# Residual rows moved from GpSimd's DMA queue to the two hardware queues, in a two-layer graph kernel

## The chip, the cores and the metric

The kernel runs on one core of a Trainium2 chip. The metric is the device time of one execution in microseconds (us), taken as the median of several runs.

## The reference

The inputs are x (4096 x 128, f32), an adjacency matrix adj (4096 x 4096, f32, 64 MB) and small weights. The output is a 4096 x 128 f32 matrix. Cut to what matters:

```python
h  = relu(layernorm(x))
t  = logmap0(proj(mobius_add(mobius_matvec(W0, h), bias)))      # per node, 4096 x 128
u  = adj @ t                                                    # layer 0: the large product
x1 = x + proj(expmap0(relu(logmap0(proj(expmap0(u))))))
h2 = relu(layernorm(x1))
left, right = context @ W_common.T @ w_left + b_left, context @ W_common.T @ w_right + b_right
logits = leaky_relu(left[:, None] + right[None, :], 0.2), -inf where adj <= 0
out = x1 + relu(softmax(logits) @ h2)                           # layer 1
```

So the whole of adj is read once for the product of layer 0, and its signs are needed again for layer 1.

## The kernel before

The kernel is written by hand, engine by engine: each engine has its own program, and semaphores (`wait_ge`, `then_inc`) are the only order between them.

**Chunks and tiles.** The 4096 output rows are worked on in NC = 8 chunks of 512 rows. A chunk of adj is loaded in 8 tiles g of 1 MB (512 rows by 512 columns), and a tile is 4 blocks k of 128 columns, so a chunk has 32 blocks. Layer 0 is phase 1, layer 1 is phase 2.

**Phase 1.** A tile comes into one of four slots (`loaded`, XSLOTS = 4) in four DMAs of 256 KB, one per 32 partitions: the SP queue issues the two of the LOW half (partitions 0 to 63, line 341), ScalarE's queue the two of the HIGH half (line 716). VectorE transposes each block (line 968, `block_turned`) into one of four `turned` slots; TensorE multiplies it (line 668); ScalarE takes the sign of two blocks at a time into `mask` (line 826, `half_signed`). SP waits for `block_turned` before it fills a slot again. ScalarE issues its HIGH DMAs behind the sign of the tile's last two blocks in program order, after its wait for `block_turned`; the sign need not have ended.

**What is done beside it.** While chunk c is multiplied, the rows of chunk p = c - 1 are finished. VectorE and ScalarE take relu, squares and sums (lines 1071 to 1080); POOL (GpSimd) does `shrink(p)`; ScalarE a tanh; POOL `residual(p)`, whose last instruction (line 534) adds relu_u to `xk`, which holds the rows of x and then those of x1 (`x1_ready`). VectorE takes the statistics of x1 behind blocks 28 and 29 (line 1086), and the variance behind block 30 (lines 1093 and 1095). POOL's `affine(p)` (lines 540 to 542) makes scale and bias of the layernorm, and ScalarE writes h2 from xk (line 804) in chunk c + 1, behind its third sign. Between these POOL does slices of side work (`beside`, lines 452 and 461).

**The x rows.** There is one buffer `xk`. Before the change POOL loads x into it (`load_x`, line 556) and stores x1 from it to the output tensor (`store_x1`, line 549), with four DMAs of 64 KB each: the store right behind `residual(p)`, the next load behind `affine(p)` and more side work, once the store has landed and h2 of the chunk was written (`h2_ready`). The load of chunk 0 stands at the start of the program, the load of chunk 7 at the end of phase 1, and the store of chunk 7 inside phase 2.

**Phase 2.** For chunk 0 of phase 2 VectorE splits adj's mask into two parts per tile (lines 1132, 1178, 1187, 1188), and makes a share of the weighted rows of h2 (line 1156); POOL makes another share (lines 585 to 589) and, in between, `shrink`, `residual` and `store_x1` of chunk 7; TensorE multiplies (line 694) when the parts (`parts_ready`, line 1188) and POOL's share (`rest0_ready`, line 589) are there. Chunks 1 to 7 reuse those rows and are alike. The rows of x1 are read back from the output tensor (line 363) and the final rows stored (line 366) by SP.

Of the kernel before, what the change touches and what calls it, by code (L numbers as in the profile page):

```python
# [44 lines left out]
Q = 32  # L45
NQ = P // Q
L = 4
CH = L * P
XSLOTS = 4
HB = 2  # L50
HALVES = L // HB
TSLOTS = 4
XT_AHEAD = 4
BESIDE = 8
LOW, HIGH = range(NQ // 2), range(NQ // 2, NQ)

MIN_NORM2 = 1e-30
# [20 lines left out]
def bass_two_graph_layers(nc, x, adj, weight, bias, context, w_common, w_left, b_left, w_right, b_right, out):  # L78
    N, D = x.shape
    C = context.shape[1]  # L80
    NK = N // P
    NC = N // CH
    TH = NC * HALVES
# [3 lines left out]
    with ExitStack() as ctx:  # L87
# [14 lines left out]
        xk = sb("xk", [P, L, D], F32)  # L102
# [119 lines left out]
        block_turned, block_multiplied, half_signed = sem("block_turned"), sem("block_multiplied"), sem("half_signed")  # L222
# [24 lines left out]
        xk_loaded, x1_ready, x1_stored = sem("xk_loaded"), sem("x1_ready"), sem("x1_stored")  # L247
# [17 lines left out]
        x_n, out_n = nodes(x), nodes(out)  # L265
# [51 lines left out]
        NG = len(groups)  # L317
        assert NK // L // 2 == L

        block = ctx.enter_context(nc.Block())  # L320


        @block.sync
        def _(sp):
            def load_nodes(t, src, into, blocks):
                for l in range(L):
                    for b in blocks:
                        sp.dma_start(by_l(t, l)[b * Q:(b + 1) * Q], src[l, b]).then_inc(into[l], 16)
            load_nodes(x_in, x_l, x_in_sem, LOW)

            for l in range(L):
                sp.wait_ge(x_in_sem[l], 16 * NQ)

            def load(c):

                for g in range(NC):
                    first_tiles = c == 0 and g < XSLOTS
                    if not first_tiles:
                        sp.wait_ge(block_turned, c * NK + L * (g - XSLOTS + 1))
                    for b in (0, 2, 1, 3) if first_tiles else LOW:  # L340
                        sp.dma_start(loaded[b * Q:(b + 1) * Q, g % XSLOTS], adj_n[c, g, b]).then_inc(
                            adj_in[g % XSLOTS], 16)
                    if c == 0 and g == XSLOTS - 1:
                        load_nodes(cx, cx_l, cx_in, range(NQ))

            def neg_left_row(c, parity):
                sp.dma_start(nl[parity], (nl_dram[c * L:(c + 1) * L] if isinstance(c, int) else
                                          nl_dram[bass.ds(c * L, L)]).rearrange("(a l) p -> a (l p)", a=1)
                             .broadcast_to([P, CH])).then_inc(nl_loaded[parity], 16)

            for c in range(NC):
                load(c)
            sp.wait_ge(nl_stored, 16 * NQ)

            sp.wait_ge(block_turned, NC * NK - (XSLOTS - 1) * L)
            neg_left_row(0, 0)

            def rows_out(p):

                os = pick(out_n, p)  # L360

                for b in range(NQ):
                    sp.dma_start(x1k[b * Q:(b + 1) * Q], os[b]).then_inc(x1_loaded, 16)
                sp.wait_ge(y_ready, p + 1)
                for b in range(NQ):
                    sp.dma_start(os[b], y[b * Q:(b + 1) * Q]).then_inc(out_stored, 16)

            def chunk_of_phase_2(c, parity):
                sp.wait_ge(parts_ready, c * NC - NC)
                neg_left_row(c, parity)  # L370
                rows_out(c - 2)

            sp.wait_ge(x1_ready, NC)
            neg_left_row(1, 1)
            sp.wait_ge(x1_stored, NC * 16 * NQ)
            sp.wait_ge(rest_ready, NK)
            sp.wait_ge(rest0_ready, NC)
            with sp.Fori(1, NC // 2) as pair:
                chunk_of_phase_2(pair * 2, 0)
                chunk_of_phase_2(pair * 2 + 1, 1)  # L380
            rows_out(NC - 2)
            for b in range(NQ):
                sp.dma_start(x1k[b * Q:(b + 1) * Q], out_n[NC - 1, b]).then_inc(x1_loaded, 16)
            for l in range(0, L, 2):
                sp.wait_ge(y_ready, NC + l // 2)
                for b in range(NQ):
                    sp.dma_start(out_n[NC - 1, b][:, l:l + 2], y[b * Q:(b + 1) * Q, l:l + 2]).then_inc(out_stored, 16)
            sp.wait_ge(out_stored, (NC + 1) * 16 * NQ)
# [3 lines left out]
        def _(pool):  # L392
# [150 lines left out]

            POOL_POST = 7

            def store_x1(p):
                pool.wait_ge(x1_ready, p + 1)
                for b in range(NQ):
                    pool.dma_start(out_n[p, b], xk[b * Q:(b + 1) * Q]).then_inc(x1_stored, 16)

            def load_x(p):
                if p:
                    pool.wait_ge(x1_stored, p * (16 * NQ))
                    pool.wait_ge(h2_ready, p)
                for b in range(NQ):
                    pool.dma_start(xk[b * Q:(b + 1) * Q], x_n[p, b]).then_inc(xk_loaded, 16)  # L556

            load_x(0)
            pool.wait_ge(v_copied, 1)
            for l in range(L):  # L560
                pool.wait_ge(cx_in[l], 16 * NQ)
# [3 lines left out]
            for p in range(NC - 1):  # L565
                shrink(p)
                beside(3 * p + 2)
                if p == NC - 2:
                    scaled_weights()
                residual(p)  # L570
                store_x1(p)
                beside(3 * p + 3)
                affine(p)
                beside(3 * p + 4)
                load_x(p + 1)

            pool.wait_ge(weight_cols, 1)
            for g in range(NC):
                ks, place_of = (slice(n * L, n * L + L) for n in (g, (g - 1) % NC))
                scaled, head, rest = h2[:, place_of, :], G[0][:, ks, 0:D], G[0][:, ks, D:2 * D]  # L580
                pool.wait_ge(h2_ready, g + 1)
                if g:
                    pool.wait_ge(rest_ready, g * L)
                weight_0 = s0_col[:, ks].unsqueeze(2).broadcast_to([P, L, D])
                nc.gpsimd.tensor_tensor(scaled, h2[:, ks, :], weight_0, ALU.mult).then_inc(rest0_scaled, 1)
                nc.gpsimd.tensor_tensor(head, h2[:, ks, :], weight_0, ALU.mult).then_inc(head0_ready, 1)
                pool.wait_ge(rest0_scaled, g + 1)
                pool.wait_ge(head0_ready, g + 1)
                nc.gpsimd.tensor_tensor(rest, scaled, head, ALU.subtract).then_inc(rest0_ready, 1)
                if g == 1:  # L590
                    shrink(NC - 1)
                if g == 2:
                    residual(NC - 1)
                    store_x1(NC - 1)
                if g == 4:
                    affine(NC - 1)

# [106 lines left out]
        def _(act):  # L704
# [8 lines left out]
            def load_high(rows, g):  # L713

                for b in HIGH:
                    act.dma_start(loaded[b * Q:(b + 1) * Q, g % XSLOTS], rows[g, b]).then_inc(adj_in[g % XSLOTS], 16)
# [94 lines left out]
            def signs(c, parity):  # L811
                number = isinstance(c, int)
                acc_of[0] = acc[1 - parity]
                steps = {}
                if c >= 1:
                    copy, squares, tanh, _ = post_steps(c - 1)
                    steps = {0: copy, 4: squares, 9: tanh}
                if c >= 2:
                    steps[2] = post_steps(c - 2)[3]
                if c == NC - 1:  # L820
                    steps[7] = exponentials
                mc = mask[:, c] if number else mask[:, bass.ds(c, 1)].rearrange("p o k i -> p (o k) i")
                for half in range(TH):
                    act.wait_ge(block_turned, c * NK + HB * (half + 1))
                    slots = half % HALVES * HB
                    nc.scalar.activation(mc[:, half * HB:(half + 1) * HB, :], turned[:, slots:slots + HB, :],  # L826
                                         ACT.Sign).then_inc(half_signed, 1)
                    if number and c == 0:
                        for k in range(XT_AHEAD + half * HB, min(NK, XT_AHEAD + (half + 1) * HB)):
                            bias_part(k)  # L830
                    if half in steps:
                        steps[half]()
                    if half % HALVES == HALVES - 1:
                        tile = half // HALVES + XSLOTS
                        if tile < NC:
                            load_high(adj_n[c], tile)
                        elif c < NC - 1:
                            load_high(adj_n[c + 1], tile - NC)

            def exponentials():  # L840
                act.wait_ge(exponents_ready, 2)
# [419 lines left out]
```

## Time and profile before

| | |
|---|---|
| median of 3 runs | 609.72 us (608.24 to 611.5) |
| the profiled execution, its own time | 609.72 us |
| its span in the trace | 607.9 us |
| busy: TensorE, VectorE, ScalarE, GpSimd | 82%, 86%, 69%, 45% of the span |
| HBM read, written | 80.02 MB, 4.21 MB |
| phase 1 (product of adj) | about 58 to 317 us of the span |

Times in the trace count from the start of the span. PE is TensorE, DVE is VectorE, ACT is ScalarE, POOL is GpSimd, SP the sync engine; ACTq and SPq are DMA issues. A row of the timeline gives start and duration in us, the engine, the line, the operation and its tiles, how many instructions were merged, and in brackets the idle time before it and what ended it.

### The profile page before, as it was taken

The page shows a single profiled execution, that of the slowest core. Times are in us where ns is not written, and L with a number is a line of the kernel's source. Part 1 is how long each engine was busy: PE and PEld are TensorE (multiplying, and loading weights), DVE is VectorE, ACT ScalarE, POOL GpSimd, SP SyncE. Part 2 cuts the span into 40 slices and gives each one's busy share as a digit, 9 for nine tenths or more (in the row PEclk, how much of TensorE's full clock was granted, in tenths as well). Part 3 has the DMA queues.
Part 4 walks back from the last instruction along what each step waited for, and adds up shares of the span by engine and source line. Part 5 has one row for each costly group of instructions (what it writes and reads, how often), then busy time and mean ns, then how long its engine had stood idle before and what let it go on. Part 6 is the DMA issues. An engine that isn't in the chain of part 4 may idle for free.

```text
span 607.9 us, 8702 instructions
## 1 busy us (share of the span) xinstructions
PE 500.0 (82%) x2695; PEld 317.0 (52%) x2695; DVE 520.0 (86%) x980; ACT 420.8 (69%) x554; POOL 271.0 (45%) x323
## 2 busy tenths in 40 slices
PE   0731999997999979996984667798989899999995
PEld 0620444332444334432422445687878787887874
DVE  3797898878788788865778999999999999999994
ACT  1965886674757466753658773888888888989871
POOL 4840037989698978672448974201011111111100
PEclk9985999999899989997995788999999999999999
DMA  6999899999999999999950100001010101011010
GB/s 156 218 224 185 156 259 292 299 285 293 245 269 297 278 266 268 295 251 206 269 113 17 36 0 17 20 19 37 18 36 18 35 17 35 17 35 35 0 35 17
DMA packets 157181, 84.59 MB, mean 139 GB/s; under 512 B 7344, under 2 KB 155056, under 8 KB 157152
## 3 DMA queue, kind: packets, MB, share of 16 engines
q1 hardware_dynamic: 88768, 47.20, 35.0%
q10 hardware_dynamic: 65968, 32.65, 23.8%
q0 software_dynamic: 2416, 4.41, 2.7%
q8 instruction: 11, 0.18, 0.1%
q14 instruction: 18, 0.15, 0.1%
HBM read 80.02 MB, written 4.21 MB: 139 GB/s over the span
## 4 chain that ended last, share of the span: by engine, by line
DVE 44%; PE 23%; DMA 15%; issue 11%; ACT 3%; ACTq 1%; POOL 1%; DVEq 1%; SPq 0%; POOLq 0%
PE ps L668 19%; DMA room<-in_adj_dram 14%; DVE room L1132 7%; DVE room L1178 5%; DVE mask L1132 5%; DVE room L1188 4%; DVE room L968 4%; DVE mask L1178 4%; PE ps L694 4%; DVE mask L1188 3%; DVE room L1156 2%; DVE h_room L1202 2%; DMA mask<-in_x_dram 1%; DVE room L1187 1%; ACT mask L826 1%
## 5 line engine op out<-in xcount | busy, mean ns | idle before, releaser
L668 PE MATMUL ps<-room 128*128 128x512 f32 x512 | 239.4, 621 | 37.7 <-DVE room L1057 19.7
L968 DVE STREAM_TRANSPOSE room<-room 128x512 f32<-128x512 f32 x256 | 170.5, 694 | 54.7 <-DMA room<-in_adj_dram 34.2
L826 ACT ACTIVATE mask<-room 128x1024 int8<-128x1024 f32 x128 | 133.4, 1053 | 97.4 <-DVE room L968 94.9
L668 PEld LDWEIGHTS ps<-room 128*128 128x128 f32 x512 | 97.0, 197 | 174.4 <-issue 106.3
L694 PE MATMUL ps<-room 128*128 128x258 f16 x1152 | 142.0, 285 | 32.3 <-DVE room L1188 29.1
L694 PEld LDWEIGHTS ps<-room 128*128 128x128 bf16 x1152 | 115.1, 101 | 58.0 <-DVE room L1188 35.0
L694 PE MATMUL ps<-room,mask 128*128 128x258 f16 x896 | 101.2, 273 | 9.5 <-DVE h_room L1202 6.4
L694 PEld LDWEIGHTS ps<-room,mask 128*128 128x128 bf16 x896 | 86.3, 97 | 23.1 <-DVE h_room L1202 8.1
L879 ACT ACTIVATE room<-mask 128x2048 bf16 (+1 forms) x36 | 68.5, 1903 | 17.1 <-PE ps L694 17.0
L603 POOL TENSOR_TENSOR h_room<-h_room 128x512 f32<-128x512 f32 x7 | 9.8, 1407 | 146.4 <-DVE post L1213 146.4
L452 POOL TENSOR_TENSOR mask<-mask,h_room 128x2048 f32<-128x2048 f32 x8 | 36.3, 4538 | 47.4 <-DVE room L1057 47.1
L879 ACT ACTIVATE mask<-mask 128x2048 bf16 (+1 forms) x28 | 53.3, 1902 | 4.7 <-PE ps L694 4.7
L1178 DVE TENSOR_TENSOR room<-room 128x2048 bf16<-128x2048 bf16 x36 | 47.4, 1318 | 2.9 <-ACT room L879 1.9
L461 POOL TENSOR_TENSOR mask<-mask 128x1024 f32<-128x1024 f32 (+6 forms) x56 | 44.9, 803 | 4.0
L911 ACT ACTIVATE h_room<-ps,factors 128x258 f32<-128x258 f32 x32 | 14.0, 472 | 32.9 <-PE ps L694 20.6
L1178 DVE TENSOR_TENSOR mask<-mask 128x2048 bf16<-128x2048 bf16 x28 | 34.7, 1238 | 1.1
L1188 DVE TENSOR_SCALAR room<-room 128x2048 bf16<-128x2048 bf16 x36 | 29.0, 805 | 0.0
L1132 DVE TENSOR_SCALAR room<-room,r_col 128x512 bf16<-128x512 f32 x42 | 27.7, 702 | 0.0
L888 ACT ACTIVATE room<-room,r_col 128x512 bf16<-128x512 f32 x38 | 25.1, 708 | 0.0
L1187 DVE TENSOR_SCALAR room<-room 128x2048 bf16<-128x2048 bf16 x36 | 24.6, 683 | 0.2
L608 POOL TENSOR_TENSOR h_room<-h_room 128x512 f32<-128x512 f32 x7 | 10.2, 1463 | 32.3 <-ACT h_room L904 32.3
L556 POOL DMA_DIRECT2D xk<-in_x_dram x32 | 18.1, 571 | 10.9 <-ACT h_room L804 10.3
(170 smaller groups left out, 563.2 us busy)
## 6 DMA issues: line engine op xcount, KB each, us to landing
room<-in_adj_dram SPq DMA_DIRECT2D x136, 256.0 KB, 8.3
room<-in_adj_dram ACTq DMA_DIRECT2D x120, 256.0 KB, 9.8
mask<-in_L_gnn_context_dram SPq DMA_DIRECT2D x16, 256.0 KB, 11.6
xk<-in_x_dram POOLq DMA_DIRECT2D x32, 64.0 KB, 6.5
out_dram<-xk POOLq DMA_DIRECT2D x32, 64.0 KB, 5.9
h_room<-out_dram SPq DMA_DIRECT2D x32, 64.0 KB, 2.3
out_dram<-h_room SPq DMA_DIRECT2D x28, 64.0 KB, 1.7
mask<-in_x_dram ACTq DMA_DIRECT2D x8, 128.0 KB, 6.3
```

The source lines that it names most:

```text
L452: side(tt(room_of, cx[:, ks, :], v_rows[:, w, :].unsqueeze(1).broadcast_to([P, BESIDE, C]), ALU.mult))
L461: side(tt(dst, room_of[:, :, 0:n], room_of[:, :, n:2 * n], ALU.add))
L668: pe.matmul(acc[parity], xt[:, k, :], turned[:, k % TSLOTS, :], start=(k == 0), stop=(k == NK - 1)).then_inc(block_multiplied, 1)
L694: mm = pe.matmul(ps[:, 2 * t + w, 0:GW], part[slot(c, g)][:, kk, t * P:(t + 1) * P], G[w][:, k, :], start=(k == 0), stop=(k == NK - 1))
L826: nc.scalar.activation(mc[:, half * HB:(half + 1) * HB, :], turned[:, slots:slots + HB, :], ACT.Sign).then_inc(half_signed, 1)
L879: nc.scalar.activation(neg[slot(c, g)], mc[:, g * L:(g + 1) * L, :], ACT.Relu, scale=4.0).then_inc(edges_ready, 1)
L888: ins = nc.scalar.activation(pos[slot(c, g)][:, kk, :], nl[parity], ACT.Sign, scale=-1.0, bias=r_col[:, k:k + 1])
L968: v.transpose(turned[:, k % TSLOTS, :].rearrange("p (l b i) -> p b l i", l=L, b=NQ), loaded[:, g % XSLOTS, :, l * Q:(l + 1) * Q].rearrange ...
L1132: ins = v.tensor_scalar(pos[slot(c, g)][:, kk, :], nl[parity], r_col[:, k:k + 1], -1.0, ALU.is_le, ALU.add)
L1178: v.tensor_tensor(pos_g, pos_g, neg_g, ALU.add).then_inc(coded, 1)
L1187: v.tensor_scalar(neg_g, pos_g, 3.0, None, ALU.is_equal)
L1188: v.tensor_scalar(pos_g, pos_g, 4.0, None, ALU.is_ge).then_inc(parts_ready, 1)
```

## The change

`load_x` and `store_x1` are no longer in POOL's program. They become helpers that take an engine and a set of partition blocks, and are called on SP for the LOW blocks and on ScalarE for the HIGH ones: the store of chunk c - 2 with tile 4 of chunk c, the load of chunk c - 1 behind tile 7 of chunk c. (For p = 0 the load moves from the start of the program to chunk 1.) Behind phase 1, SP alone stores chunk 6 and loads chunk 7, and stores chunk 7 where it used to wait for `x1_ready`. Also, SP's wait before it fills a slot again is now for `half_signed` (the signs of the tile are taken) and no longer for `block_turned`.

```diff
+STORE_AT, LOAD_AT = 4, 7
...
+        def store_x1(eng, p, blocks):
+            eng.wait_ge(x1_ready, p + 1)
+            for b in blocks:
+                eng.dma_start(out_n[p, b], xk[b * Q:(b + 1) * Q]).then_inc(x1_stored, 16)
+
+        def load_x(eng, p, blocks):
+            if p:
+                eng.wait_ge(x1_stored, p * (16 * NQ))
+                eng.wait_ge(h2_ready, p)
+            for b in blocks:
+                eng.dma_start(xk[b * Q:(b + 1) * Q], x_n[p, b]).then_inc(xk_loaded, 16)
...
@@ SP, load(c)
-                        sp.wait_ge(block_turned, c * NK + L * (g - XSLOTS + 1))
+                        sp.wait_ge(half_signed, c * TH + HALVES * (g - XSLOTS + 1))
...
+                    if g == STORE_AT and c >= 2:
+                        store_x1(sp, c - 2, LOW)
+                    if g == LOAD_AT and c >= 1:
+                        load_x(sp, c - 1, LOW)
...
             sp.wait_ge(block_turned, NC * NK - (XSLOTS - 1) * L)
             neg_left_row(0, 0)
+            store_x1(sp, NC - 2, range(NQ))
+            load_x(sp, NC - 1, range(NQ))
...
-            sp.wait_ge(x1_ready, NC)
+            store_x1(sp, NC - 1, range(NQ))
...
@@ POOL
-            load_x(0)
             pool.wait_ge(v_copied, 1)
...
                 residual(p)
-                store_x1(p)
                 beside(3 * p + 3)
                 affine(p)
                 beside(3 * p + 4)
-                load_x(p + 1)
...
                     residual(NC - 1)
-                    store_x1(NC - 1)
...
@@ ScalarE, signs(c), behind the HIGH DMAs of a tile
+                        if tile == STORE_AT and c >= 2:
+                            store_x1(act, c - 2, HIGH)
+                        if tile == LOAD_AT and c >= 1:
+                            load_x(act, c - 1, HIGH)
```

## Rows read from the trace of the kernel before

**Rows 1.** The page: busy time by engine; DMA issues with size and us to landing.
```profile
PE 500.0 (82%) x2695; PEld 317.0 (52%) x2695; DVE 520.0 (86%) x980; ACT 420.8 (69%) x554; POOL 271.0 (45%) x323
...
room<-in_adj_dram SPq DMA_DIRECT2D x136, 256.0 KB, 8.3
room<-in_adj_dram ACTq DMA_DIRECT2D x120, 256.0 KB, 9.8
```

**Rows 2.** Chain of waits in order of time: start, duration, what.
```profile
131.78 11.40 DMA room<-in_adj_dram
...
157.46 20.21 PE ps L668 x48
```

**Rows 3.** Windows: stretch, length, busy us of each engine, clock, DMA share, GB/s.
```profile
58.00:67.00 9.00, 9.00 (x15) 3.81 (x16) 5.85 (x14) 6.45 (x14) 0.00 (x0) 0.68 0.30 71
...
152.00:174.00 22.00, 22.00 (x51) 9.70 (x50) 17.65 (x28) 15.60 (x20) 15.93 (x19) 0.91 1.16 248
...
236.00:246.00 10.00, 9.85 (x23) 4.00 (x22) 8.72 (x20) 4.89 (x5) 9.28 (x11) 1.00 1.20 288
...
272.00:280.00 8.00, 2.74 (x7) 1.19 (x6) 1.53 (x5) 2.00 (x2) 0.59 (x1) 0.92 1.29 144
```

**Rows 4.** ScalarE's timeline at the end of a tile in chunk 4.
```profile
196.56 1.06 ACT L826 ACTIVATE mask<-room 128x1024 int8<-128x1024 f32 x1 [0.94 <-DVE room L968]
196.57 2.79 ACTq L716 DMA_DIRECT2D room<-in_adj_dram  x2
```

**Rows 5.** DMA queues in four windows: 116.4:118.4, 131.4:134, 134:138, 520:521.8.
```profile
q0 software_dynamic: 128, 0.26, 37.2%
...
q0 software_dynamic: 128, 0.26, 39.9%
...
q1 hardware_dynamic: 1151, 0.57, 59.9%
...
q1 hardware_dynamic: 305, 0.14, 37.8%
```

**Rows 6.** Timeline, blocks 28 to 30 of chunks 3 and 4 (VectorE, then POOL).
```profile
176.78 0.71 DVE L968 STREAM_TRANSPOSE room<-room 128x512 f32<-128x512 f32 x1 [0.55 <-DMA room<-in_adj_dram]
...
179.93 1.50 DVE L1095 TENSOR_SCALAR post<-mv 128x4 f32<-128x4 f32 x1
...
211.64 3.67 DVE L1095 TENSOR_SCALAR post<-mv 128x4 f32<-128x4 f32 x1
...
206.89 1.28 POOL L534 TENSOR_TENSOR xk<-relu_u,xk 128x512 f32<-128x512 f32 x1
208.47 2.28 POOL L549 DMA_DIRECT2D out_dram<-xk  x4 [0.29 <-POOL xk L534]
210.76 4.52 POOL L452 TENSOR_TENSOR mask<-mask,h_room 128x2048 f32<-128x2048 f32 x1
```

**Rows 7.** VectorE's timeline at the end of phase 1, behind blocks 28 and 30.
```profile
312.72 0.45 DVE L1086 BATCH_NORM_STATS2 stats<-xk 128x6 f32<-128x128 f32 x2
...
315.23 0.17 DVE L1095 TENSOR_SCALAR post<-mv 128x4 f32<-128x4 f32 x1
```

**Rows 8.** Timeline at the start of phase 2 (VectorE, then POOL).
```profile
322.34 3.56 DVE L1156 SCALAR_TENSOR_TENSOR room<-h_room,factors,room 128x128 f16<-128x128 f32 x4
...
332.51 0.60 DVE L1156 SCALAR_TENSOR_TENSOR room<-h_room,factors,room 128x128 f16<-128x128 f32 x2
...
319.97 2.25 POOL L556 DMA_DIRECT2D xk<-in_x_dram  x4 [2.73 <-ACT h_room L804]
```

**Rows 9.** Timeline at tiles 1 and 3, phase 2's first chunk (VectorE, POOL, TensorE).
```profile
333.64 0.68 DVE L1188 TENSOR_SCALAR room<-room 128x2048 bf16<-128x2048 bf16 x1
...
346.36 3.36 DVE L1188 TENSOR_SCALAR room<-room 128x2048 bf16<-128x2048 bf16 x1
...
344.32 2.78 POOL L549 DMA_DIRECT2D out_dram<-xk  x4 [0.29 <-POOL xk L534]
...
350.84 1.45 PE L694 MATMUL ps<-room 128*128 128x258 f16 x6 [3.19 <-POOL room L589]
```

More of the change, by code:

```diff
@@ L544, in _ @@
             POOL_POST = 7
[L546 to L556, printed above, removed]
-            load_x(0)
             pool.wait_ge(v_copied, 1)
```

## The prediction

> **What bounds the kernel now.** I read the page's busy line first [rows 1]: no engine is full, so one must go by stages. The chain of waits in order of time [rows 2] shows phase 1 as an alternation, of which two pieces stand there: 20 us of TensorE's product, then pieces of 10 to 12 us that are one adj DMA from issue to landing. The windows [rows 3] tell why: once phase 1 is under way the DMA share is 1.16 to 1.20 of the 16 engines, and the rate is 288 GB/s when it is good. A tile of 1.05 MB then takes 3.6 us, and TensorE, busy 9.85 us of 10, needs about as much. DMA and TensorE are in balance; VectorE and ScalarE follow. There is a poorer state too: 248 GB/s in 152:174, at nearly the same DMA share. It begins just after a long stop of VectorE at L1095, an operation on 128x4 that takes 0.17 us when POOL is still [rows 7] and 3.67 us in chunk 4 [rows 6], where it ends with POOL's L452, which began before it; chunk 2 has such a stop too, and both times the poorer state follows for some 20 us. In phase 2 DMA is nearly idle; in its first chunk VectorE is the bound and POOL stops it in the same way [rows 8, 9].
>
> **The change part by part.** The sum is made against the profiled execution, 609.72 us (span 607.9 and 1.8 around it), which is also the median of the runs shown.
>
> (a) SP now waits for the signs. Today both halves of a tile are issued together: the HIGH pair at 196.57, 0.01 us after the sign of 1.06 us began [rows 4]. LOW will start at least 1.06 us later. While two or three tiles are queued, nothing is lost: landing takes 8.3 and 9.8 us [rows 1], some 5 us of it queue. LOW lands 1.5 us ahead of HIGH, which covers the delay too. It costs only where the queues have run nearly empty: at the first tiles (71 GB/s in 58:67) and behind the two long stops at L1095 [rows 3, 6]. Three times 1.06 us for half the bytes is 1.6 us. Bounds: 0, and 3 if the full delay counts each time.
>
> (b) The x rows go through the hardware queues. On q0, a store of 0.26 MB took 37.2% of the engines for 2.0 us, 0.74 us; a load 39.9% of 2.6 us, 1.04 us. On q1 0.26 MB of adj take 59.9% x 4 us x 0.26/0.57, 1.09 us; SP's store of rows in phase 2 took 37.8% of 1.8 us for 0.14 MB, so 1.27 us for 0.26 MB [rows 5]. Loads cost the same; a store costs 0.53 more, divided by the share of 1.2 that runs at once 0.44 us. Six stores: 2.6 us. The load of chunk 0 moves from a quiet place into the loaded stretch: 0.9. Of these 3.5 us a part falls where TensorE and not DMA holds the chain [rows 2]; I put it at a quarter. I take 2.5; bounds 0 and 5.
>
> (c) POOL issues no DMA in phase 1. Per chunk it gains 4 issues at 0.57 behind L534 with 0.29 of waiting, 2.6 us [rows 6], and 2.3 at the load. But the load of x now stands behind tile 7 in both queues, and tile 7 is what VectorE takes at block 28, as soon as it lands. 0.13 MB on each queue at 0.144 MB/us is 0.9 us after the tile; L534 (1.28) can start only then, so `x1_ready` comes about 2.3 us after the tile has landed; today it comes about as the tile lands, and L1086 has no idle time before it [rows 7]. So POOL's L452 starts where it does now, and in the even chunks the stop at L1095 behind it ends where it does now. In the odd chunks L461's shorter pieces are behind it: in chunk 3 the stop ended 4.7 us after tile 7 came (176.78 to 181.43, rows 6); in future L1095 begins 2.3 + 2.8 = 5.1 us after it (2.8 for two transposes, L1086 and L1093, as from 312.72 to 315.23 and a little more) and I add 1 for one piece: 1.4 us later. Two or three tiles are then in the slots or queued, so I take 0; what it costs if that cover is gone is a rival below.
>
> (d) Waits before the load (`x1_stored`, `h2_ready`): the store is issued with tile 4, three tiles (10.9 us) ahead of the load, and lands behind tile 4 in 10 to 12 us. SP and ScalarE stand there 0 to 2 us. Behind SP is the next tile's LOW pair, which has its own wait 3.6 us later; behind ScalarE the next sign, and ScalarE has room (busy 4.89 us of 10 in 236:246, rows 3). 0; bound 2.
>
> (e) The end of phase 1 has no later tile to catch up with. VectorE reaches L1086 at 312.72 [rows 7]; the last tile has come at about 312.1, so x of chunk 6 lands at about 313.0 and x1 is ready at 314.4: 1.7 us of waiting, passed on to blocks 29 to 31, to `affine`, to h2 and to phase 2. Bounds 0 and 3.
>
> (f) Start of phase 2. POOL now waits for h2 to issue the load (319.97, 2.25 us) and only then, at 322.2, starts its share, just as VectorE starts four L1156, which take 3.56 us; two alone take 0.60 [rows 8]. It has stood idle since 317.2 (2.73 us). Without the load it starts its share at about 318.5, once the weights' first columns are there, 3.7 us earlier, and is done before them: 3.56 to 1.2 is a gain of 2.4 us on the chain. Bounds 0 and 3.
>
> (g) Store of chunk 7. POOL's 4 issues (2.78 us) go, and L585 to L589 of tile 3 move from 347.1 to about 344.1. VectorE's L1188 took 3.36 us there (0.68 at tile 1) and TensorE waited 3.19 us for L589 [rows 9]. POOL's three then meet VectorE's L1156 and L1187 instead, and L1188 ends near 347.6, not 349.7: gain 2.1. Bounds 0 and 3.2.
>
> Sum: 1.6 + 2.5 + 1.7 - 2.4 - 2.1 = +1.3, so 611.0 us. The rest of phase 2 is untouched and shifts with it. Within 0.5% (606.7 to 612.8) is about what a measurement here can't tell from no change.
>
> A rule speaks against term (b). The Trainium skill, page "DMA: Bandwidth & Descriptors", section "Issuing engines are not separate DMA queues", says that DMAs from the scalar, sync and gpsimd engines run on the same 16 DMA engines, and that the engine which issues matters only for the sequencer's time. By that rule (b) is no term at all; by rows 5 the loads agree with it and the stores do not (0.74 against 1.27 us).
>
> **The rivals.**
>
> *R1, the order in the queues doesn't matter (faster).* The queues stay full, so (a) is hidden, x costs the same on every queue, and x interleaves with tile 7, so (e) is half. For it: loads on q0 and on q1 cost alike [rows 5], and the LOW half has 1.5 us to spare [rows 1]. Against: the store row. 0.9 - 4.5 = -3.6: 606.1 us.
>
> *R2, the hole goes.* In 272:280 the rate is 144 GB/s, half of normal, and TensorE is busy for 2.74 us of 8 [rows 3]. POOL's store of x1 of chunk 5 is in q0 at that time with 4-byte stores that stay. If it is the mix that blocks, 4 us come back: 607.0. Against: nothing shows that x1 has a part in it.
>
> *R3, DMA drops into its poorer state more often (slower).* The short stops at L1095, as the 1.50 us of chunk 3, are followed by the good rate, those of 3.7 by 248 GB/s [rows 3, 6]. In the odd chunks VectorE will wait 1.7 us at L1086 and about 1 us at L1095; with LOW's refill another 1.06 us late the queues may run dry there as well. One such stretch costs 22 x (1 - 248/288) = 3.1 us; two more: 617.2. It decides from a stop near 2.5 us on, between the two sizes seen. Against: a wait at L1086 starts only when tile 7 has come, with the x rows queued behind it, so there is 0.9 us more in the queues than today.
>
> *R4, POOL's free time does nothing.* Its instructions meet other operations of VectorE for the same price, so (f) and (g) are 0: 615.5. For it: in phase 2 each of VectorE's slow rows has an instruction of POOL beside it [rows 8, 9]. Against: in (f) there is a free stretch of VectorE, the wait for h2, to take POOL's share.
>
> **How the numbers follow.** Forecast 0.38, R1 0.24, R2 0.08, R3 0.22, R4 0.08. Own range of the forecast 607.5 to 614.5. Faster: 0.06 of the forecast, 0.16 of R1, 0.05 of R2, together 0.27. Same: 0.24, 0.08, 0.03, 0.01 and 0.01, together 0.37. Slower: 0.08, 0.21 of R3, 0.07 of R4, together 0.36. The range 604 to 618 takes in the prices of all cases.
>
> **What would show it.** (a) LOW issued at the end of the sign, and time to landing of SP's adj DMAs down towards or below 7.5 us. (b) No x packets on q0, and stores of 512-byte packets on q1 and q10. (c), (e) VectorE idle at L1086 for POOL's L534, about 1.7 us in each chunk of phase 1, and in the last one the end of phase 1 that much later. (f) Four L1156 in about 1.2 us at the start of phase 2. (g) L1188 of tile 3 near 1.5 us, and no wait of TensorE for L589. The forecast is wrong if the windows of phase 1 show more than two stretches near 250 GB/s (R3), if VectorE never waits at L1086, or if phase 2 is not shorter by about 4 us.

## The result, and the profile after

| | before | after |
|---|---|---|
| median | 610.61 us (608.24 to 613.87, 4 runs) | 632.28 us (627.44 to 636.43, 4 runs) |
| span of the profiled execution | 607.9 us | 625.0 us |

The ratio is 1.0302, 95% interval 1.0251 to 1.0353: the change makes the kernel 3% slower. The forecast was 611.0 us with a range of 604 to 618, so the time lies outside it. All ratios below come from executions in the faster of two states that the runs of one kernel fall into, and the traces of e11 and e12 alone are of slower executions, 637.98 and 657.79 us.

First, where the time went. The last block of each chunk of phase 1 is transposed at these times in the two traces (worked out from the semaphore events of `block_turned`):

| chunk | 0 | 1 | 2 | 3 | 4 | 5 | 6 | 7 |
|---|---|---|---|---|---|---|---|---|
| before, us | 86.0 | 116.8 | 150.8 | 182.0 | 215.9 | 246.4 | 282.7 | 316.0 |
| after, us | 86.1 | 120.2 | 155.6 | 189.8 | 227.2 | 263.8 | 303.7 | 337.6 |

Phase 1 ends 21.6 us later. The span is only 17.1 us longer (625.0 against 607.9), so the rest, nearly all of it phase 2, is 4.5 us shorter. Such readings of one trace carry an error of about 2 us: e7 below has phase 1 as before, and it ends at 318.2 us and not at 316.0. The loss is spread over the chunks from 1 on, 1.4 to 6.1 us in each but the last (0.6): a steady cost and no single hole.

The page of the kernel after: busy line, three groups of instructions (busy, mean ns, idle time and what ended it), and the DMA issues with their time to landing, to be held against [rows 1].

```profile
PE 503.0 (80%) x2695; PEld 313.2 (50%) x2695; DVE 510.6 (82%) x980; ACT 420.0 (67%) x554; POOL 234.4 (38%) x259
...
L975 DVE STREAM_TRANSPOSE room<-room 128x512 f32<-128x512 f32 x256 | 167.8, 690 | 71.4 <-DMA room<-in_adj_dram 34.0
L829 ACT ACTIVATE mask<-room 128x1024 int8<-128x1024 f32 x128 | 132.5, 1052 | 120.0 <-DVE room L975 92.4
...
L553 POOL TENSOR_TENSOR xk<-relu_u,xk 128x512 f32<-128x512 f32 x8 | 10.2, 1270 | 40.6 <-DMA xk<-in_x_dram 40.6
...
room<-in_adj_dram SPq DMA_DIRECT2D x136, 256.0 KB, 9.8
room<-in_adj_dram ACTq DMA_DIRECT2D x120, 256.0 KB, 9.0
```

TensorE's busy time is about that of before (503 against 500 us). SP's half of a tile, which landed 8.3 us after its issue before and was the earlier one, now takes 9.8; ScalarE's went from 9.8 to 9.0. The order of the halves has turned round.

Windows of the kernel after, three of them those of [rows 3] (length, busy us of each engine, clock, DMA share, GB/s):

```profile
152.00:174.00 22.00, 21.19 (x48) 8.63 (x48) 18.15 (x32) 12.84 (x17) 15.41 (x17) 0.93 1.20 246
236.00:246.00 10.00, 8.85 (x19) 3.13 (x20) 7.78 (x14) 6.47 (x9) 3.06 (x4) 1.00 1.21 247
272.00:280.00 8.00, 7.70 (x18) 2.92 (x16) 6.02 (x13) 5.59 (x7) 2.68 (x4) 1.00 1.20 250
...
190.00:240.00 50.00, 43.90 (x98) 17.28 (x98) 33.75 (x60) 28.78 (x38) 30.61 (x37) 0.97 1.22 235
```

The same 50 us of the kernel before:

```profile
190.00:240.00 50.00, 45.77 (x103) 18.85 (x102) 40.12 (x67) 29.63 (x36) 41.23 (x50) 0.97 1.18 273
```

The DMA share is the same, 1.2 of the engines in each window, and the rate is 235 against 273 GB/s. The DMA engines are as busy as before and move less: each packet takes longer. What [rows 3] showed as a passing poorer state (248 GB/s in 152:174) is now most of phase 1 from 156 us on: of the eight stretches of 20 us from there to 316, seven have 208 to 251 GB/s and one has 266.

VectorE, ScalarE and POOL of the kernel after around the end of chunk 1, then VectorE in chunk 4:

```profile
115.93 0.49 DVE L1093 BATCH_NORM_STATS2 stats<-xk 128x6 f32<-128x128 f32 x2 [1.63 <-POOL xk L553]
...
118.48 1.09 DVE L1102 TENSOR_SCALAR post<-mv 128x4 f32<-128x4 f32 x1
...
103.33 2.21 ACTq L331 DMA_DIRECT2D xk<-in_x_dram  x2
105.58 1.06 ACT L829 ACTIVATE mask<-room 128x1024 int8<-128x1024 f32 x1 [2.61 <-issue]
...
114.64 1.26 POOL L553 TENSOR_TENSOR xk<-relu_u,xk 128x512 f32<-128x512 f32 x1 [3.75 <-DMA xk<-in_x_dram]
...
224.71 1.92 DVE L1102 TENSOR_SCALAR post<-mv 128x4 f32<-128x4 f32 x1
```

VectorE waits 1.63 us for x1, as forecast. And ScalarE, which issues its two x DMAs in 2.21 us, is held there: it stands idle for 2.61 us before its next sign. In the whole trace ScalarE's sign waits 25.1 us in 7 places for its own DMA issues.

### The profile page after: what moved, and what is told of

Read it like the earlier page. It is cut to its first block, busy times and chain, and to the rows that moved or that the text cites. A ratio compares the mean times of both kernels' runs of the same rounds, so it can differ in the third digit from the quotient of the medians.

```text
span 625.0 us, 8712 instructions
## 1 busy us (share of the span) xinstructions
PE 503.0 (80%) x2695; PEld 313.2 (50%) x2695; DVE 510.6 (82%) x980; ACT 420.0 (67%) x554; POOL 234.4 (38%) x259
## 4 chain that ended last, share of the span: by engine, by line
DVE 44%; DMA 22%; issue 11%; ACT 7%; PE 6%; SPq 5%; POOL 3%; ACTq 2%; DVEq 1%; POOLq 0%
DMA xk<-in_x_dram 11%; DMA room<-in_adj_dram 10%; DVE room L1139 6%; DVE room L975 5%; DVE room L1185 5%; DVE mask L1139 5%; DVE mask L1185 4%; DVE room L1195 4%; PE ps L671 4%; ACT mask L829 3%; DVE mask L1195 3%; PE ps L697 3%; SPq L354 2%; SPq L331 2%; DVE h_room L1209 2%
## 5 line engine op out<-in xcount | busy, mean ns | idle before, releaser
L671 PE MATMUL ps<-room 128*128 128x512 f32 x512 | 246.4, 627 | 52.9 <-DVE room L975 32.3
L975 DVE STREAM_TRANSPOSE room<-room 128x512 f32<-128x512 f32 x256 | 167.8, 690 | 71.4 <-DMA room<-in_adj_dram 34.0
L671 PEld LDWEIGHTS ps<-room 128*128 128x128 f32 x512 | 95.1, 196 | 198.8 <-DVE room L975 108.9
L697 PE MATMUL ps<-room 128*128 128x258 f16 x1152 | 136.4, 279 | 31.7 <-DVE room L1195 31.7
L697 PEld LDWEIGHTS ps<-room 128*128 128x128 bf16 x1152 | 112.5, 99 | 54.3 <-DVE room L1195 37.3
L697 PE MATMUL ps<-room,mask 128*128 128x258 f16 x896 | 102.8, 275 | 9.5 <-DVE h_room L1209 6.3
L606 POOL TENSOR_TENSOR h_room<-h_room 128x512 f32<-128x512 f32 x7 | 9.8, 1405 | 145.4 <-DVE post L1220 145.4
L918 ACT ACTIVATE h_room<-ps,factors 128x258 f32<-128x258 f32 x32 | 13.9, 471 | 30.8 <-PE ps L697 17.9
L539 POOL TENSOR_TENSOR post<-post,powers 128x8 f32<-128x8 f32 x8 | 13.3, 1668 | 46.9 <-DVE post L1087 46.9
L1139 DVE TENSOR_SCALAR room<-room,r_col 128x512 bf16<-128x512 f32 x42 | 28.6, 723 | 0.0
L553 POOL TENSOR_TENSOR xk<-relu_u,xk 128x512 f32<-128x512 f32 x8 | 10.2, 1270 | 40.6 <-DMA xk<-in_x_dram 40.6
L1195 DVE TENSOR_SCALAR room<-room 128x2048 bf16<-128x2048 bf16 x36 | 25.4, 705 | 0.0
L895 ACT ACTIVATE room<-room,r_col 128x512 bf16<-128x512 f32 x38 | 25.1, 708 | 0.0
L1194 DVE TENSOR_SCALAR room<-room 128x2048 bf16<-128x2048 bf16 x36 | 24.6, 683 | 0.2
```

The costliest lines, as they stand in the source:

```text
L671: pe.matmul(acc[parity], xt[:, k, :], turned[:, k % TSLOTS, :], start=(k == 0), stop=(k == NK - 1)).then_inc(block_multiplied, 1)
L697: mm = pe.matmul(ps[:, 2 * t + w, 0:GW], part[slot(c, g)][:, kk, t * P:(t + 1) * P], G[w][:, k, :], start=(k == 0), stop=(k == NK - 1))
L895: ins = nc.scalar.activation(pos[slot(c, g)][:, kk, :], nl[parity], ACT.Sign, scale=-1.0, bias=r_col[:, k:k + 1])
L975: v.transpose(turned[:, k % TSLOTS, :].rearrange("p (l b i) -> p b l i", l=L, b=NQ), loaded[:, g % XSLOTS, :, l * Q:(l + 1) * Q].rearrange ...
L1139: ins = v.tensor_scalar(pos[slot(c, g)][:, kk, :], nl[parity], r_col[:, k:k + 1], -1.0, ALU.is_le, ALU.add)
L1194: v.tensor_scalar(neg_g, pos_g, 3.0, None, ALU.is_equal)
```

## The experiments

All are edits of the kernel before or of the kernel after ("the changed kernel"). The ratio is always to the kernel before, run on the same chip in the same session (medians of 611.1 to 615.5 us), and the interval in brackets is the 95% one. e12 and e13 do not compute the right output, as said there.

### Which part of the change costs

Theory A: ScalarE's x DMAs hold up the signs. B: the later refill of SP's half by itself. C: the x rows, landing behind tile 7.

**e1: the kernel before with only the new wait.**

```diff
-                        sp.wait_ge(block_turned, c * NK + L * (g - XSLOTS + 1))
+                        sp.wait_ge(half_signed, c * TH + HALVES * (g - XSLOTS + 1))
```

> The kernel before with one edit: SP waits for half_signed, not block_turned, before it fills a slot; the x rows stay with POOL. Theory A (the cost comes from x DMAs issued on ScalarE, which hold up its signs): a sign that is never held up is 1.1 to 1.5 us behind the transposes, so 610 to 613 us. Theory B (the later LOW refill is the cost by itself): 625 us or more, with windows of phase 1 near 240 GB/s. Theory C (x lands behind tile 7, POOL and VectorE wait for it): 610 us, as nothing of that is in here.

Measured: 625.94 us, 1.0281 (1.0214 to 1.0348). One wait, which delays one queue by some 1.1 us, costs about as much by itself as the whole change.

**e2: the changed kernel with the old wait.** The opposite diff, in the changed kernel.

> The changed kernel with one edit undone: SP waits for block_turned again; the x rows stay on the SP and ScalarE queues. Theory A: the signs are still held up seven times at tile 7 and at tile 4 (about 25 us of ScalarE idle without a releaser), VectorE still waits for them, but the refill of LOW no longer does: 620 to 627 us. Theory B: 608 to 613 us. Theory C: 630 us, no change.

Measured: 613.85 us, 1.0065 (1.0033 to 1.0098). Phase 1 ends at 323.7 us. So moving the x rows costs phase 1 7.7 us, and the wait on top of it 13.9 more.

**e3 and e4: the changed kernel with all x DMAs on SP,** with the new wait and with the old one.

```diff
-            store_x1(act, c - 2, HIGH)      # ScalarE, tile 4
-            load_x(act, c - 1, HIGH)        # ScalarE, tile 7
-            store_x1(sp, c - 2, LOW)
-            load_x(sp, c - 1, LOW)
+            store_x1(sp, c - 2, range(NQ))
+            load_x(sp, c - 1, range(NQ))
```

> The changed kernel, but all four x DMAs of a chunk, store and load, are issued by SP and none by ScalarE; SP still waits for half_signed. Theory A: ScalarE's idle time without a releaser before L829 falls from 25 us to under 3, VectorE no longer waits 24 us for signs, and phase 1 gets most of its 21.6 us back: 612 to 619 us; what is left is POOL's wait for x. Theory B: 630 us. Theory C: 632 us or more, since all of x now lies behind LOW in one queue.

> Both edits together: x DMAs on SP alone, and SP waits for block_turned. Theory A: as e3 or 1 to 3 us less, 610 to 617 us. Theory B: 608 to 613 us. Theory C: 630 us or more. If it is far from e2 and e3 both, the two edits work on each other.

Measured: 639.54 us, 1.0475 (1.0413 to 1.0537), and 615.24 us, 1.009 (1.0049 to 1.013). Theory A falls: without any x DMA on ScalarE it is slower, not faster. All the x bytes now lengthen the queue that is already behind. Theory C falls too, as it gave e2 and e4 630 us. Theory B is right on which runs lose, but not on the sizes: it gave e3 630 us and e2 and e4 at most 613.

### Late, or uneven

B1: a later refill means fewer bytes in flight. B2: the two queues are uneven, and a tile is there only when its later half is. D: long stops of VectorE at L1095 bring the poorer rate.

**e5: both queues late. e6: only ScalarE's late.** In the kernel before; e5 has SP's new wait too.

```diff
+                        act.wait_ge(half_signed, c * TH + half + 1)     # ahead of load_high
```

> The kernel before with both halves of a tile refilled only when its signs have ended: SP waits for half_signed, and ScalarE waits for half_signed as well before it issues the HIGH pair. Theory B1 (what costs is that the refill is about 1.1 us later: fewer bytes in flight): as e1 or worse, 626 to 632 us. Theory B2 (what costs is that the two queues no longer get their halves at the same moment, so LOW always comes second and a tile is complete only when its slower half is): 611 to 616 us, with LOW's time to landing back under HIGH's.

> The kernel before with the mirror of e1: SP refills LOW at block_turned as before, and only ScalarE's HIGH pair waits for half_signed. Theory B1: half of the bytes late, like e1, 622 to 630 us. Theory B2: the same uneven start with the sides swapped, 622 to 630 us, with HIGH's landing time up and LOW's down. If it is near 611, neither holds as it stands: then it is SP's queue that must not be second.

Measured: e5 612.37 us, 1.0033 (1.0 to 1.0065); e6 632.86 us, 1.0362 (1.0288 to 1.0436). The DMA issues of the page (us to landing) of e1, then e5, then e6:

```profile
room<-in_adj_dram SPq DMA_DIRECT2D x136, 256.0 KB, 10.2
room<-in_adj_dram ACTq DMA_DIRECT2D x120, 256.0 KB, 9.1
```

```profile
room<-in_adj_dram SPq DMA_DIRECT2D x136, 256.0 KB, 7.6
room<-in_adj_dram ACTq DMA_DIRECT2D x120, 256.0 KB, 8.7
```

```profile
room<-in_adj_dram SPq DMA_DIRECT2D x136, 256.0 KB, 9.0
room<-in_adj_dram ACTq DMA_DIRECT2D x120, 256.0 KB, 10.2
```

With both late the time to landing falls by about the delay, 0.7 and 1.1 us, as the queue is shorter by it. With one late, the half that is asked for later takes 10.2 us, and the other changes by only 0.7 us against before (9.1 for 9.8 in e1, 9.0 for 8.3 in e6). B1 falls, B2 stands, though e6 lies above the 622 to 630 us that it gave.

**e9: the changed kernel with ScalarE late as well** (e5's line in it).

> The changed kernel, and ScalarE too waits until its own sign of both halves of the tile has ended before it issues the refill of the upper blocks, so that both halves of a tile are asked for at about the same moment again. B2 (what costs is that one half of a tile is asked for about 1.1 us after the other): most of the changed kernel's loss goes, and what moving x costs by itself (1.0065 with the old wait) stays: 1.004 to 1.012, some 613 to 618 us. B1 (what costs is that fewer bytes are in flight) or D (the poorer rate of the transfers comes whatever the waits are): it stays near the changed kernel, 1.025 or more.

Measured: 617.9 us, 1.0109 (1.0038 to 1.018). By the midpoints, two thirds of the changed kernel's loss goes when the other queue is delayed too; what is left is within the error of e2's 1.0065.

**e8 and theory D.** e7 and e8 change nothing in the waits. e7 moves only the load of x of chunk 7 and the store of x1 of chunk 7 from POOL to SP, with semaphores of their own. e8 also puts `affine(p)` ahead of a slice of side work:

```diff
-                beside(3 * p + 3)
                 affine(p)
+                beside(3 * p + 3)
```

> The kernel before, and of the change only its last two moves: the load of x of chunk 7 and the store of x1 of chunk 7 are issued by SP and not by POOL, with semaphores of their own. Phase 1 is as before. Theory: POOL's share and VectorE's L1156 and L1188 no longer meet at the start of phase 2, -4.5 us: 606 to 607 us. Rival (that gain needs phase 1 to end differently, or POOL meets other operations): 610 to 611 us.

> e7 and one more edit: in phase 1 POOL does affine(p) before its next piece of side work, so VectorE's L1095 finds POOL idle (0.17 us and not up to 3.8). Theory D (the long stops at L1095 empty the queues and bring the poorer DMA state): -4.5 of e7 and up to 5 us more, 601 to 605 us. Rival (phase 1 goes by the DMA rate, and the stops are made up for): as e7, 606 us.

Measured: e7 608.78 us, 0.9966 (0.9927 to 1.0005); e8 610.13 us, 1.0019 (0.9974 to 1.0064). Windows of e8:

```profile
144.00:174.00 30.00, 29.27 (x68) 11.86 (x68) 23.09 (x47) 19.36 (x24) 27.78 (x32) 1.00 1.19 293
196.00:206.00 10.00, 8.66 (x19) 3.06 (x17) 5.14 (x9) 4.66 (x6) 8.83 (x15) 1.00 1.21 250
216.00:226.00 10.00, 9.00 (x21) 3.30 (x19) 6.99 (x13) 7.37 (x11) 7.44 (x13) 1.00 1.22 234
```

The poorer stretch of 152:174 is gone with the stop before it, chunk 3 ends at 176.7 and not at 182.0. But poorer stretches come at 196 and 216 in its place, and chunk 7 ends at 319.2 (e7: 318.2). So theory D falls for the time: all of VectorE's stops at this place are gone in e8 (0.17 us each), and no time is gained. The stop is not what makes the rate poor, or not alone. What starts such a stretch in these two kernels stays open.

### Why uneven queues are slow

The packets of the trace say more than the landings. Three windows of e1 (DMA packets, MB and rate; then the queues: packets, MB, share of 16 engines), 154:155, 156:157.4 and 176:180; q1 is SP's queue, q10 ScalarE's:

```profile
DMA packets 428, 0.21 MB, mean 213 GB/s; under 512 B 12, under 2 KB 428, under 8 KB 428
...
q10 hardware_dynamic: 397, 0.20, 111.3%
q1 hardware_dynamic: 31, 0.01, 9.8%
...
DMA packets 622, 0.31 MB, mean 222 GB/s; under 512 B 16, under 2 KB 622, under 8 KB 622
...
q1 hardware_dynamic: 565, 0.28, 110.1%
q10 hardware_dynamic: 57, 0.03, 12.7%
...
DMA packets 2333, 1.16 MB, mean 290 GB/s; under 512 B 66, under 2 KB 2333, under 8 KB 2333
...
q1 hardware_dynamic: 1167, 0.58, 60.1%
q10 hardware_dynamic: 1166, 0.58, 60.0%
```

The engines are full in all three. With both queues at work alike, 290 GB/s; with one nearly alone, 213 or 222. In most of 151:175 of e1 the queues take turns like this, a good 2 us each, which is a half tile at this rate (0.52 MB at 213 GB/s are 2.5 us). In 160:170 e1 has 215 GB/s.

One queue alone fills one half of the partitions, 0 to 63 or 64 to 127. So either a queue alone is slow, or writing to one half is. The next six runs split the blocks of a tile otherwise. M1 to M5 are the theories of the expectations: the order of the queues is all (M1), neighbouring partitions written at once matter (M2), writing one half at the same moment costs (M3), what is read at the same moment costs (M4), a queue must keep to its own half (M5).

**e10: the kernel before, with mixed halves. e11: the same, and SP late.**

```diff
-LOW, HIGH = range(NQ // 2), range(NQ // 2, NQ)
+LOW, HIGH = (0, 2), (1, 3)
```

> The kernel before with SP loading the blocks 0 and 2 of each tile and ScalarE 1 and 3, in place of 0 and 1 on SP and 2 and 3 on ScalarE. A control for the next run. If which partitions a queue fills is of no matter (M1, the order of the two queues is all): 0.995 to 1.005. If two queues that write neighbouring partitions at once get in each other's way or help (M2): a per cent or more to either side.

> The same split of the blocks, and SP waits for both halves of the sign, as in the changed kernel; ScalarE's refill is issued as before, about 1.1 us sooner. M1 (the loss comes from the order of the two queues, whichever partitions they fill): 2 to 3.5 per cent over the run with the split alone, near 1.028. M2 (it comes from one queue alone writing the upper half of the partitions for 1.1 us): under 1.5 per cent over it.

Measured: e10 658.74 us, 1.0764 (1.0684 to 1.0844), the slowest kernel of all, with no wait changed. e11 629.89 us, 1.0287 (1.0201 to 1.0372): in this split the late refill makes the kernel faster by 4.4%. M1 falls. So does M2 as it stood: it gave e11 up to 1.5% over e10, and e11 is under it. A window of e10, 161:166:

```profile
DMA packets 2155, 1.07 MB, mean 214 GB/s; under 512 B 64, under 2 KB 2155, under 8 KB 2155
...
q1 hardware_dynamic: 1080, 0.54, 61.0%
q10 hardware_dynamic: 1075, 0.53, 60.9%
```

Here the two queues are in step, as in the third window of e1, and the rate is 214, not 290 GB/s. What differs is that the blocks 0 and 1 are written together, and then 2 and 3: one half of the partitions at a time.

**e12 and e13: the side written and the side read, one at a time.** e10 changed both. e12 keeps e10's split of the partitions but the old order of the reads; e13 the other way round. Two of four blocks then lie in the wrong partitions.

```diff
+SOURCE = (0, 2, 1, 3)        # e12 also has LOW, HIGH = (0, 2), (1, 3)
...
-                        sp.dma_start(loaded[b * Q:(b + 1) * Q, g % XSLOTS], adj_n[c, g, b]).then_inc(
+                        sp.dma_start(loaded[b * Q:(b + 1) * Q, g % XSLOTS], adj_n[c, g, SOURCE[b]]).then_inc(
```

> The kernel before with its source order kept (SP reads the column blocks 0 and 1, ScalarE 2 and 3), but SP writes the partition blocks 0 and 2 and ScalarE 1 and 3, so each block lands in partitions that are not its own for half of them: the output is of wrongly placed blocks, the work is the same. M3 (what costs is that both queues write the same half of the partitions, 0 to 63 or 64 to 127, at the same moment): as slow as the run that swapped both, 1.06 to 1.09. M4 (what costs is which stretches of memory the queues read at the same moment): 0.99 to 1.01.

> The complement: SP writes the partition blocks 0 and 1 and ScalarE 2 and 3 as before, but SP reads the column blocks 0 and 2 and ScalarE 1 and 3 (two of the four blocks again land in wrong partitions). M3: 0.99 to 1.01. M4: 1.06 to 1.09.

Measured: e12 649.63 us, 1.0577 (1.0485 to 1.067); e13 612.02 us, 0.9972 (0.993 to 1.0015). It is the side written: M4 falls, M3 stands, with e12 a little below the 1.06 that it gave. e13 has 291 GB/s with both queues in step:

```profile
DMA packets 5815, 2.91 MB, mean 291 GB/s; under 512 B 183, under 2 KB 5812, under 8 KB 5812
...
q1 hardware_dynamic: 2923, 1.45, 60.2%
q10 hardware_dynamic: 2889, 1.43, 59.2%
```

e10's ratio is 1.8% above e12's, but they were measured on different chips and the intervals (1.0684 to 1.0844, 1.0485 to 1.067) nearly touch. Whether the order of the reads has a share of its own is not shown.

**e14 and e15: a crossed split,** `LOW, HIGH = (0, 3), (2, 1)`, with the old wait and with SP late.

> The kernel before with SP loading the blocks 0 and then 3 of a tile and ScalarE 2 and then 1. With the queues in step, the blocks 0 and 2 are written together and then 3 and 1: always one of each half of the partitions, though neither queue keeps to a half. In the kernel before, ScalarE's queue is some 100 to 150 packets of 512 ahead of or behind SP's, so a quarter of the time the two now meet in one half. M3 (at the same moment): a small loss, 1.01 to 1.04. M5 (a queue has to keep to its own half): as slow as the split that mixed them, 1.06 to 1.09. M4 or none of these: 0.99 to 1.01.

> The same crossed split, and SP waits for both halves of the sign, so that its refill starts about half a block or more after ScalarE's. M3: the two queues now write the same half for most of the time, so it is worse than the wait alone (1.028) by a good deal: 1.05 to 1.09. If the offset alone costs, whatever is written (M1): 1.02 to 1.035 over the run with the crossed split alone, which is then at 1.00.

Measured: e14 653.31 us, 1.0653 (1.055 to 1.0757); e15 650.11 us, 1.0578 (1.0484 to 1.0673). e15 is in M3's range. e14 is not: 1.01 to 1.04 was expected of M3, and 1.06 fits M5, that a queue must keep to its half. The packets tell more. Stretches of 0.4 us of phase 1 (70 to 280 us, without those that carry POOL's packets) give each queue's packets, and their running count gives the block that each queue is at. "In step" is 40 to 60% of the packets on SP's queue, "alone" over 90% on one. Each cell gives the share of the stretches and their mean GB/s. The shares depend by a few points on where the stretches are laid, and by up to ten in the three columns that need the block:

| | in step, two halves | in step, one half | in step, at the change of a block | uneven | alone |
|---|---|---|---|---|---|
| before | 75%, 281 | | | 23%, 245 | 2%, 235 |
| e13 | 78%, 281 | | | 21%, 242 | 1%, 227 |
| e5 | 67%, 276 | | | 29%, 249 | 3%, 240 |
| e9 | 57%, 270 | | | 41%, 257 | 2%, 248 |
| e1 | 53%, 279 | | | 36%, 233 | 11%, 212 |
| e6 | 45%, 270 | | | 45%, 231 | 9%, 212 |
| after | 45%, 271 | | | 47%, 240 | 8%, 215 |
| e3 | 39%, 268 | | | 38%, 238 | 23%, 213 |
| e11 | 24%, 274 | 13%, 213 | 37%, 238 | 22%, 230 | 4%, 223 |
| e10 | 7%, 264 | 26%, 214 | 34%, 227 | 31%, 213 | 3%, 216 |
| e12 | 13%, 259 | 22%, 213 | 31%, 229 | 34%, 218 | |
| e14 | 19%, 241 | 22%, 217 | 39%, 233 | 20%, 218 | |
| e15 | 12%, 253 | 32%, 219 | 35%, 239 | 16%, 223 | 5%, 213 |

Two queues in one half have the rate of one queue alone, 213 to 219 against 212 to 216 GB/s where "alone" is not rare; two queues in two halves have 259 to 281 in all but the crossed kernels. In e11 no queue keeps to a half, and where they are in two halves they reach 274: against M5. e14's loss is larger than expected in part because its queues drift: they were in one half, or at the change, for 61% of the time, not a quarter. Where they were in two halves they had only 241 GB/s. The running count is blurred over 16 engines, but that does not explain it: in stretches of 0.2 us in which both queues are at least a fifth of a block away from a change, e11 in two halves reaches 281 GB/s, and e14 has 230. So what slows the crossed split stays open, and M5 is not excluded for it.

e3, the slowest kernel with the old split, is also the one with most of its stretches alone.

The mean rates also give the size of e1's loss: over the same stretches its mean rate is 255 GB/s, that of before 271, and 250 us of phase 1 x (1 - 255/271) is 15 us; e1's phase 1 ends 15.1 us later.

The Trainium skill, page "SBUF — State Buffer", section "Door 1: The DMA port swizzle (why `[64,N]` ≈ `[32,N]`)", says that the partitions 0 to 63 reach only eight of 16 ports, with an asymptote of about 218 GB/s, and 64 to 127 the other eight. The 212 to 219 GB/s of these runs agree with it. The same page, section "Can I just issue two DMAs to hit both halves?", answers no: two such DMAs at once were only 6% above one. Here the measurement differs and decides: two DMAs of two queues, one to each half, have 281 against 214 GB/s, 31% more.

## Why the prediction was wrong, point by point

**(a), the step that failed.** The forecast put SP's wait at +1.6 us, at most 3, and it is 15 in e1 and 14 in the changed kernel. Its premise was that a delay is hidden while tiles are queued, and that "LOW lands 1.5 us ahead of HIGH, which covers the delay too". The first half of it is true of a delay of both queues (e5: 1.0033, where the delay itself was 1.1 us). But the pair of queues was priced as one resource. The time to landing is made of the rate, and the rate depends on both queues being at work at once; in step, 290 GB/s, taking turns, 215. The delay did not use up slack of 1.5 us, it put the queues out of step, and they stay so over several tiles. The sign that the forecast named for itself, SP's time to landing at 7.5 us or below, came out as 9.8, and 7.6 in e5, where both are late.

[Rows 3] held the clue: 248 and 288 GB/s at nearly the same share of the engines. The forecast read the poorer rate as a consequence of VectorE's stop at L1095. In the kernel before, at most 4% of the 0.4 us stretches of each ten us from 90 to 150 are out of step, at 280 to 305 GB/s; in 160 to 170 it is about three quarters, at 242. What put them out of step there stays open.

**(b) to (e), the x rows in phase 1.** Forecast 2.5 + 1.7 = 4.2 us together, measured 7.7 in e2. (b) itself can't be told apart from the rest by these runs. Of (c) and (e) the wait came as said: VectorE waits at L1093 for POOL's L553, 10.9 us in 7 places (forecast 1.7 each), 1.13 in the last one. But (c) had the long stops of the even chunks end where they did before, and they did not: the seven stops at L1102 (L1095 before) sum to 7.4 us for 11.6, and that of chunk 4 is 1.92 for 3.67. (d) missed the wait: it put SP's and ScalarE's waits and issues at 0 because "ScalarE has room". The x issues hold ScalarE (2.61 us at 105.58; 25.1 us in all), the signs come late, and in e2 VectorE's transposes then wait 38.8 us in 24 places for the sign (in the kernel before 1.8 us in 4 places). But these waits are not shown to be what lengthens phase 1: in e4 ScalarE issues no x DMA and VectorE waits for no sign, and its phase 1 ends at 324.0 us against 323.7 in e2, with 18.7 us of waiting for x1 in place of 9.7. So the 7.7 us are the cost of the move as a whole, and their parts stay open. That the late signs also make (a) worse in the changed kernel, where SP waits for them, is likely and not shown.

**(f) and (g), phase 2.** Forecast -4.5 us together, measured -4.5 (17.1 - 21.6). That exact match is luck in part. From the end of phase 1 to the end of the span, the seven traces with both moves (after, e2, e3, e4, e7, e8, e9) have 287.4 to 288.5 us, and the ten without (before, e1, e5, e6, e10 to e15) have 290.5 to 292.2: a gain of 3.4 by the means. The start of phase 2 after, VectorE, against the 3.56 us of [rows 8]:

```profile
344.25 1.13 DVE L1163 SCALAR_TENSOR_TENSOR room<-h_room,factors,room 128x128 f16<-128x128 f32 x4
```

(f) is 3.0 us (21.6 at the end of phase 1, 18.6 at the end of the first tile's L1195), 2.4 were forecast. (g) is 1.6 by the same reading (18.6 to 17.0), 2.1 were forecast, and at another place. L1195 of tile 3 takes 1.52 us, as the forecast's sign said (3.36 before), but it ends no earlier, as L1139 and L1163 ahead of it take longer (2.66 us for 0.87, 1.47 for 0.60); the gain came at the fifth and the tenth tile in order. e7 has these two alone, and its times lie 0.3% under before, at the edge of what its interval tells from nothing.

**The Trainium skill's rule on the issuing engines.** By it (b) is no term, and e2 and e4 don't contradict it: x on both queues or on SP alone, 1.0065 and 1.009. For the tiles it does not give the time: which queue a DMA is in, and when, decides what is written at the same moment.

**The rivals.** R1 (the order in the queues is of no matter) is refuted by e1. R2's hole in 272:280 is gone (250 GB/s against 144), but chunk 6 is no shorter for it (39.9 us against 36.3), and a stretch much like it has come at 288, with no store of x1 on POOL's queue. The window and POOL's queue in it:

```profile
288.00:296.00 8.00, 5.29 (x12) 1.81 (x10) 2.49 (x4) 2.13 (x3) 0.00 (x0) 1.00 1.21 157
...
q0 software_dynamic: 64, 0.00, 0.8%
```

So the store of x1 is not what makes it. R3 said that the poorer state would come more often, and it does; but its cause was taken to be VectorE's stops, which e8 speaks against, and its price 6 us where the mean rates give some 18 (250 x (1 - 252/271)). R4 is refuted by phase 2.

No version beat the kernel before by more than the measurement tells. The only parts for which the traces show a gain are e7's moves in phase 2.

## What to carry to other kernels

If two queues each fill one half of the partitions of a tile, treat them as a pair: a wait that is put on one should be put on the other at the same place, or both can slow down (1.028 and 1.036 against 1.003 here). Extra transfers on one queue alone cost no more than on both while that queue waited early (e4 against e2), and 1.7% more when it was the late one (e3 against the changed kernel). Price a wait not by the slack of its own transfer but by what runs together because of it; a DMA share that stays full while GB/s fall is a sign of such a loss. And before you blame a delay of one queue, delay both alike and see whether the loss stays.

## What the runs showed of the hardware

- Writes from HBM to one half of the partitions run at 212 to 219 GB/s with all 16 DMA engines busy, from one queue or two; to both halves at once, with each queue keeping to its half, at up to 291 (mean 281 in the kernel before and in e13). The share of busy engines is 1.2 in both cases, and the mean packet of 512 B takes 34 ns with two halves in step (e1, 176:180) and 45 to 46 with one half (e1, 154:155 and 156:157.4; e10, 161:166).
- Two queues that wait for the same slot can fall into taking turns, 2 us each, and stay so for over 20 us (e1, most of 151 to 175 us).
- DMAs that ScalarE issues hold up its own next instruction: 25.1 us in 7 places in the kernel after, with 26 more issues of 64 KB in the loaded stretch. In the kernel before such waits sum to 0.5 us in 2 places of that stretch.
